# Columns of h by transposing transfers, and routing at tile 11, in a GNN and mixture-of-experts kernel

### What is the reference?

```
a2 = (adj + adj.T) / 2 + I;  a2 = d^-1/2 a2 d^-1/2, d = row sums   # 2048 x 2048
x = x + (adj @ a2) @ layernorm(x)
h = layernorm(x) * gamma + beta
shared = silu(h @ q(sw1).T) @ q(sw2).T                           # q: ternary, scale per row
top, gate = argmax, max of softmax(h @ router.T)                 # one expert per token
routed = gate * (silu(h @ q(ew1[top]).T) @ q(ew2[top]).T)
out = x + shared + routed
```

### What does the change do?

The columns of h come from DMA transfers that transpose on the way, from the DRAM scratch for shared tiles and from the gathered rows in SBUF for routed tiles; TensorE's transposes and ScalarE's copies are gone. There are six column buffers, four of them in memory that z held; gathered rows have two slots instead of four. Logits run five tiles ahead. The routing arithmetic stands at tiles 11 to 13. First product 0 waits for the shared weights alone, and its PSUM banks are others. TensorE reads the expert number of the next tile halfway through the first product of the present one. Small work (router parts, scale turn, silu table, gate store) is moved.

```diff
-RING = 4
+RING = 6
 AHEAD = RING - 1
+ROUTE_TILE = 12
...
-        ht = [work[:, 8192:9216], work[:, 9216:10240], zf[:, 4 * D:5 * D].bitcast(F16), zf[:, 5 * D:6 * D].bitcast(F16)]
-        hrow = work[:, 10240:12288].rearrange("p (b n) -> p b n", b=2)
-        SLOTS = 4
+        ht = [zf[:, r * D:(r + 1) * D].bitcast(F16) for r in range(4)] + [work[:, 8192:9216], work[:, 9216:10240]]
+        SLOTS = 2
...
-        ps_ht = bank[6][:, :].bitcast(F16)
-        ps_h = [[bank[0], bank[1]], [bank[2], bank[3]]]
-        ps_y = [bank[4], bank[5]]
+        ps_h = [[bank[4], bank[5]], [bank[0], bank[1]]]
+        ps_y = [bank[2], bank[3]]
...
+            def load_shared(n):
+
+                if n >= RING:
+                    sp.wait_ge(m1_ok, n - RING + 1)
+                    sp.wait_ge(r_ok, n - RING + 1)
+                elif n >= 4:
+                    sp.wait_ge(ln_seq, 5 * 14 + 6)
+                    sp.wait_ge(x1_stored, 16 * NT // 2)
+                else:
+                    sp.wait_ge(p2_step, 2 * NT + 2 * n + 2)
+                sp.wait_ge(h_stored[n % 2], 16 * (n // 2) + 16)
+                sp.dma_start(columns_of(n), h_dram[n * P:(n + 1) * P, :], transpose=True).then_inc(ht_in[n % RING], 16)
+
+            def load_routed(n):
+                sp.wait_ge(hrow_got[n % SLOTS], 16 * ((n - NT) // SLOTS) + 16)
+                sp.wait_ge(m1_ok, n - RING + 1)
+                sp.dma_start(columns_of(n), hslot[n % SLOTS], transpose=True).then_inc(ht_in[n % RING], 16)
...
+            for n in range(2):
+                load_shared(n)
+            macro(2, MACROS - 1, False)
...
+            for n in range(4, RING):
+                load_shared(n)
+            for n in range(RING, NT):
+                load_shared(n)
+                next_base(n - RING + 2)
+            for n in range(NT - RING + 2, NT):
+                next_base(n)
+
+            for n in range(NT, NT + 3):
+                load_routed(n)
...
+            for n in range(NT, TILES - 1):
+                load_scale(n, n % 2)
+                if n + 3 < TILES:
+                    load_routed(n + 3)
...
-            def columns(n, r, used):
-
-                act.wait_ge(tr2_ok, n + 1)
-                if used is not None:
-                    act.wait_ge(m1_ok, used)
-                nc.scalar.activation(ht[r], ps_ht, ACT.Copy).then_inc(ht_ok, 1)
...
+            shared_tile(0, 0, [], [(route, 0), (norm_parts, 0, 12), (turn_s2, 2, 2 * CHUNKS), (norm_parts, 1, 12)])
+            shared_tile(1, 1, [2], [(route, 1), (norm_parts, 2, 12), (norm_parts, 0, 14)])
+            shared_tile(2, 0, [4], [(route, 3), (norm_parts, 1, 14)])
+            shared_tile(3, 1, [6], [(route, 5), (norm_parts, 2, 14)])
...
-            def rows_to_columns(n, r, shared):
-                if shared:
-                    pe.wait_ge(hrow_in[r % 2], slot_count(n, r % 2) + 16)
-                    rows = hrow[:, r % 2, :]
-                else:
-                    pe.wait_ge(hrow_got[r], (n - NT - r) * 4 + 16)
-                    rows = hslot[r]
-                if not (isinstance(n, int) and n == 0):
-                    pe.wait_ge(ht_ok, n)
-                for k in range(2 * DB):
-                    last = nc.tensor.transpose(ps_ht[:, k * P:(k + 1) * P], rows[:, k * P:(k + 1) * P], ident[:, :])
-                last.then_inc(tr2_ok, 1)
...
+            def columns_in(n):
+                pe.wait_ge(ht_in[n % RING], 16 * (n // RING) + 16)
+
+            def first_product(n, u, ahead=None):
+
+                b, nxt = n % 2, None
+                columns_in(n)
+                if n >= 2:
                     pe.wait_ge(pre_ok, 2 * n - 2)
                 for f in range(FB):
+                    if f == FB // 2 and ahead is not None:
+                        nxt = load_unit(ahead)
...
+            pe.wait_ge(x1_ok, Y_GROUPS[2][0])
+            pe.wait_ge(wt_ok, SHARED_CHUNKS)
+            first_product(0, 0)
+            pe.wait_ge(r3_ok, 1)
             pe.wait_ge(wt_ok, 2 * CHUNKS)
...
+            logits(0)
             pe.wait_ge(x1_ok, NT - 2)
...
+            first_product(1, 0)
+            logits(1)
             pe.wait_ge(x1_ok, NT)
...
+            second_product(0, 0)
+            logits(2)
...
+            u, before_u = load_unit(NT), 0
+            for n in range(NT, TILES):
+                nxt = first_product(n, u, n + 1 if n + 1 < TILES else None)
+                second_product(n - 1, before_u)
+                u, before_u = nxt, u
+            second_product(TILES - 1, before_u)
```

More of the change, by code:

```diff
@@ L101, in build @@
         zf = zreg[:, :].bitcast(F32)
-        xg_z = zf[:, 0:4 * D].rearrange("p (t d) -> p t d", d=D)
         s2bc = zf[:, 7 * D:9 * D].rearrange("p (b d) -> p b d", b=2)
@@ L118, in build @@
         h1hl = work[:, 4096:8192].rearrange("p (b h n) -> p b h n", b=2, h=2)
-        ht = [work[:, 8192:9216], work[:, 9216:10240], zf[:, 4 * D:5 * D].bitcast(F16), zf[:, 5 * D:6 * D].bitcast(F16)]
-        hrow = work[:, 10240:12288].rearrange("p (b n) -> p b n", b=2)
-        SLOTS = 4
+        ht = [zf[:, r * D:(r + 1) * D].bitcast(F16) for r in range(4)] + [work[:, 8192:9216], work[:, 9216:10240]]
+        xg_z = raw[:, :, :].rearrange("p b (t d) -> p (b t) d", d=D)
+        SLOTS = 2
         gb = sb("gb", [P, 2, D], F32)
@@ L130, in build @@
         part = [v.rearrange("p (h n) -> p h n", h=2) for v in part]
-        hslot = [hb[:, 0, :], hb[:, 1, :], hrow[:, 0, :], hrow[:, 1, :]]
+        hslot = [hb[:, 0, :], hb[:, 1, :]]
         ident = sb("ident", [P, P], F16)
@@ L185, in build @@
         tacc = late([ROUTED_TILES])[0:1, :]
-        rtr = late([DB, E])
+        rtr = s2t.rearrange("p (d e) -> p d e", e=E)
         assert taken[0] <= 2 * NT * D // 2
         zero_row = xb[:, :, :].rearrange("p b d -> p (b d)")[:, 0:BASE_W]
-        lane_no = zf[:, 0:2 * D].bitcast(F16).rearrange("p (l t) -> p l t", t=NT)
-        lane_hot = zf[:, 2 * D:4 * D].bitcast(F16).rearrange("p (l t) -> p l t", t=NT)
+        lane_no = work[:, 10240:12288].rearrange("p (l t) -> p l t", t=NT)
+        lane_hot = zf[:, 4 * D:6 * D].bitcast(F16).rearrange("p (l t) -> p l t", t=NT)
         taken[0] = 6 * D
@@ L272, in build @@
         pads_stored = sem("pads_stored")
-        hrow_in = [sem("hrow_in0"), sem("hrow_in1")]
+        ht_in = [sem(f"ht_in{i}") for i in range(RING)]
         s2_in = [sem("s2_in0"), sem("s2_in1")]
@@ L278, in build @@
         out_stored = [sem("out_stored0"), sem("out_stored1")]
-        tr2_ok = sem("tr2_ok")
-        ht_ok = sem("ht_ok")
         m1_ok = sem("m1_ok")
@@ L321, in build @@
         EARLY_CHUNKS = ROUNDS * EARLY + 2 * EARLY_W1
+        SHARED_CHUNKS = EARLY_CHUNKS + 4 * STEPS
         S2_FROM = (CHUNKS - 32, 0, 0)
@@ L425, in _, with columns_of @@
             sp.wait_ge(z_acc, 1)
+            def columns_of(n):
+                return ht[n % RING].rearrange("p (k t) -> p k t", t=P)
+            def load_shared(n):
[13 more added lines that the diff above has]
+                sp.dma_start(columns_of(n), hslot[n % SLOTS], transpose=True).then_inc(ht_in[n % RING], 16)
             for g in range(3):
@@ L428, in _ @@
                 macro(g, m0, g == 0)
-                with sp.Fori(m0 + 1, m0 + NT // STEPS) as m:
+                with sp.Fori(m0 + 1, m0 + NT // STEPS - (g == 2)) as m:
                     macro(g, m, False)
+            for n in range(2):
+                load_shared(n)
+            macro(2, MACROS - 1, False)
             for b in range(2):
@@ L434, in _ @@
                              ).then_inc(xz_in[b], 16)
-            def load_shared(n, b):
-                sp.wait_ge(h_stored[b], slot_count(n, b) + 16)
-                sp.dma_start(hrow[:, b, :], h_dram[ds(n * P, P), :]).then_inc(hrow_in[b], 16)
             def load_base(n, b):
@@ L443, in load_base @@
                 sp.dma_start(base_t[:, b, 0:D], x1_dram[ds(n * P, P), :]).then_inc(base_in[b], 16)
-            for b in range(2):
-                sp.wait_ge(tr_ok, 2 * CHUNKS - 1 + b)
-                load_shared(b, b)
+            for n in range(2, 4):
+                load_shared(n)
             sp.wait_ge(s2_stored[1], 64)
@@ L452, in _, with next_base @@
                 load_base(b, b)
[L453 to L468, removed]
+            def next_base(n):
+                sp.wait_ge(y_stored[n % 2], 16 * (n // 2))
+                load_base(n, n % 2)
+            for n in range(4, RING):
+                load_shared(n)
+            for n in range(RING, NT):
+                load_shared(n)
+                next_base(n - RING + 2)
[3 more added lines that the diff above has]
+                load_routed(n)
             sp.wait_ge(unit_ok, 1)
@@ L473, in _, with load_scale @@
             sp.wait_ge(s2_stored[2], 64)
[L474 to L478, removed]
+            def load_scale(n, b):
+                u = sp.value_load(unit[0:1, ds(n, 1)], min_val=0, max_val=UNITS - 1)
+                sp.wait_ge(y_ok, n - 1)
```

(208 more changed lines are left out.)

### What did one profiled run look like?

One profiled execution on the slowest core, in us unless ns is written; L12 is line 12 of the kernel. 1 busy time (PEld: TensorE's weight loads), 2 busy tenths in 40 slices (PEclk: granted clock), 3 DMA queues, 4 the chain that ended last, 5 costly groups with the idle time before them and its releaser, 6 DMA issues.

```text
span 763.7 us, 17679 instructions
## 1 busy us (share of the span) xinstructions
PE 690.0 (90%) x5737; PEld 413.7 (54%) x5738; DVE 491.3 (64%) x1071; ACT 426.5 (56%) x764; POOL 201.8 (26%) x195
## 2 busy tenths in 40 slices
PE   0989999989999999999877688999988999999996
PEld 0334444545544554444333376877765767777773
DVE  4878948546665556788788676766674555455554
ACT  2666639859987676676376544343444343434341
POOL 1233300000000000476666251610020443434332
PEclk9999999999999999999999889999999999999998
DMA  8999923416558777775655635354346554434431
GB/s 352 417 416 421 396 89 126 143 63 194 186 186 271 281 255 268 206 229 158 234 194 192 234 98 180 102 175 152 102 134 85 156 146 122 138 128 127 133 109 35
DMA packets 55586, 145.70 MB, mean 191 GB/s; under 512 B 8814, under 2 KB 8814, under 8 KB 51440
## 3 DMA queue, kind: packets, MB, share of 16 engines
q1 hardware_dynamic: 41792, 115.64, 44.7%
q0 software_dynamic: 6960, 20.99, 8.6%
q10 hardware_dynamic: 6784, 8.42, 3.6%
HBM read 127.69 MB, written 19.16 MB: 192 GB/s over the span
## 4 chain that ended last, share of the span: by engine, by line
PE 64%; DVE 12%; DMA 12%; issue 6%; ACT 4%; ACTq 1%; DVEq 1%; SPq 0%; POOL 0%; POOLq 0%
PE bank L1452 17%; PE bank L1476 15%; PE bank L1315 9%; PE bank L1317 9%; PE bank L1316 9%; DMA region<-in_adj_t 5%; DMA work<-in_w 3%; PE bank L1349 2%; PE bank L1439 2%; DVE work L1026 2%; DMA work<-in_adj_t 2%; ACT junk L693 1%; DVE work L1093 1%; DVE region L1121 1%; PE bank L1336 1%
## 5 line engine op out<-in xcount | busy, mean ns | idle before, releaser
L1476 PE MATMUL bank<-region,work 128*128 (+1 forms) x624 | 141.3, 379 | 6.6 <-DVE work L1175 4.9
L1452 PE MATMUL bank<-work,region 128*128 128x128 f16 x1984 | 120.3, 223 | 5.8 <-ACT work L817 3.9
L1452 PEld LDWEIGHTS bank<-work,region 128*128 (+1 forms) x1984 | 116.5, 100 | 12.3 <-issue 5.3
L1315 PE MATMUL bank<-zreg,work 128*128 (+1 forms) x256 | 99.1, 387 | 16.1 <-DVE work L1093 13.8
L817 ACT ACTIVATE work<-bank 128x1024 f16<-128x1024 f16 x31 | 31.7, 1023 | 126.7 <-PE bank L1439 105.3
L1175 DVE SCALAR_TENSOR_TENSOR work<-work 128x512 f16<-128x512 f32 x78 | 58.1, 747 | 67.1 <-ACT work L830 67.1
L1317 PE MATMUL bank<-zreg,work 128*128 (+1 forms) x256 | 99.1, 387 | 0.0
L1316 PE MATMUL bank<-zreg,work 128*128 (+1 forms) x256 | 99.0, 387 | 0.0
L1476 PEld LDWEIGHTS bank<-region,work 128*128 128x128 f16 x624 | 58.4, 98 | 74.9 <-DVE work L1175 4.8
L1315 PE MATMUL bank<-region,work 128*128 128x512 f16 (+1 forms) x192 | 74.0, 386 | 23.1 <-DVE region L946 23.1
L534 POOL TENSOR_TENSOR rb<-rb,power 128x2 f32<-128x2 f32 x16 | 17.1, 1069 | 272.1 <-DVE rb L1087 272.1
(11 more groups left out here) (162 smaller groups left out, 1056.0 us busy)
## 6 DMA issues: line engine op xcount, KB each, us to landing
work<-in_w SPq DMA_DIRECT2D x62, 512.0 KB, 3.8
region<-in_adj SPq DMA_DIRECT2D x16, 1024.0 KB, 10.8
region<-in_adj_t SPq DMA_DIRECT2D x16, 1024.0 KB, 7.5
work<-in_adj_t SPq DMA_DIRECT2D x32, 384.0 KB, 4.1
zreg<-s_scratch SPq DMA_DIRECT2D x39, 256.0 KB, 3.6
xb<-in_w SPq DMA_DIRECT2D x10, 512.0 KB, 3.3
zreg<-in_x SPq DMA_DIRECT2D x4, 1024.0 KB, 9.6
h_scratch<-hb POOLq DMA_DIRECT2D x16, 256.0 KB, 3.4
```

The source lines that it names most:

```text
L1315: nc.tensor.matmul(dst, a_hi, b_hi, start=start, stop=False, skip_group_check=True)
L1452: last = nc.tensor.matmul(ps_h[b][f // 4][:, (f % 4) * P:(f % 4 + 1) * P], w, ht[r][:, c:c + P], start=(f % 4 == 0 and d == 0 and h == 0), ...
L1476: last = nc.tensor.matmul(ps_y[b][:, :].rearrange("p (d c) -> p d c", d=DB), h1hl[:, b, h, f * P:(f + 1) * P], w, start=(f == 0 and h == 0 ...
```

### How fast was the old version?

| what | value |
|---|---|
| median time of three runs | 766.95 us (762.51 to 838.85) |
| profiled execution, its own time | 765.31 us |
| its span | 763.7 us |
| TensorE matmul busy | 690.0 us, 90% of the span |
| VectorE busy | 491.3 us, 64% |
| ScalarE busy | 426.5 us, 56% |
| TensorE busy in 560 to 640 us | 73.93 of 80 us |
| TensorE busy in 640 to 763.7 us | 115.52 of 123.70 us |
| a routed tile's first and second product in the chain of waits | 3.57 and 3.62 us |
| 16 DMA engines in 640 to 763.7 us | 36% busy, 112 GB/s |

### What did the forecast say?

TensorE was taken to set the end of the feed-forward half. Gains of 17.5 (transposes) + 2 (routed issue) + 8 (earlier start) + 2 (logits' wait) = 29.5 us turn 766.95 into about 737 us, range 722 to 758.

### Faster or slower?

The edit cost 4.4% of the run time.

| what | before | after |
|---|---|---|
| median of ten runs each | 765.68 us | 800.02 us |
| ratio after to before, 95% interval | | 1.0444 [1.0404, 1.0484] |
| span of the profiled execution | 763.7 us | 794.9 us |
| TensorE matmul busy | 690.0 us (90%) | 693.2 us (87%) |
| ScalarE busy | 426.5 us | 390.0 us |

One execution of each kernel (838.85 and 2468.76 us) counts as slow and is left out of the ratio. The last row, read from TensorE's timelines, locates the loss; tiles are counted from 0. The second half starts 8.6 us earlier and is 5.0 us ahead at tile 5. Six tiles later it is 11.8 us behind; at tile 18 it is 18.8 us behind, at tile 38 31.5 us. So 16.8 us are lost in shared tiles 5 to 11, 7 us around the first routed tiles, and 12.7 us evenly over the routed ones: from tile 18 to 38 one takes (776.66 - 610.72) / 20 = 8.30 us, before 7.66 us.

What follows compares the result with a forecast made beforehand.

Steps and rivals of the forecast that it cites:

- The step that failed: Feed-forward half: the ring of six column buffers hides any transposing transfer that keeps under a tile's 7.2 us.
- Transposes taken away: Feed-forward tiles: eight transposes of h on TensorE's chain, 0.45 us per tile, come off; 17.5 us over 39 tiles.
- Reads moved inside the products: Routed tiles: up to 0.30 us of issue, now loaded inside the product, put at 0.1 us per tile, 2 us gained.
- An earlier start of the second half: Start of feed-forward half: first product starts once shared weights are in; 8 of 10 us of waits and slow clock gained.
- The wait of the logits for VectorE: Start of feed-forward half: of the logits' 2.65 us wait, 2 us counted as gain.
- Earlier routing: Handover to routed tiles: still hangs on a store of 4.59 us and a load of 5.23 us; no gain.
- The wait of some 4 us that was forecast at tile 16: Handover to routed tiles: TensorE again waits some 4 us for columns, as SyncE issues a load ahead of the transposing transfer.
- The rival, transfers that pace the tiles: 39 serial transposing transfers of about 8.5 us pace the tiles, giving about 788 us; slower by over 2%, chance 0.12.

### Why was the prediction wrong?

**The main cause** is where the transposing loads stand in SyncE's stream, which issues in order. They need only a free buffer and their rows. But for shared tiles they stand behind loads of x1 that wait for the store of an earlier tile, and for routed tiles the loads of the experts' scales stand behind them. Three moves of order, with nothing else changed, brought the kernel from 1.0444 of the time before to 1.0088: four fifths of the loss. Putting the shared tiles' transposing loads ahead of the x1 loads alone gave 782.84 us, putting the routed ones behind one more scale load alone 790.48 us, from 800.02 us; both together, with the store of the gates moved behind tile 15, gave 771.0 us, where the kernel before took 762.46 us beside it.

**The step that failed** was that six column buffers hide any transposing transfer shorter than a tile's 7.2 us. The transfers are shorter: some 1.25 us of issue, and medians of 3.1 to 4.9 us to landing. But a buffer hides only the time by which its load is issued early, and the loads were issued late. TensorE waited 37.8 us for columns, and the products behind most of those waits ran at a lower clock (5.36 us instead of 3.73 after one of 3.61 us, with 0.67 of full speed granted on average; the mean granted clock was 0.83 from 600 to 620 us, around the wait of 7.50 us, and 1.00 from 640 to 700 us).

**Transposes taken away, counted as a gain of 17.5 us.** On shared tiles right in size: once the loads were issued in time, a shared tile fell from 7.67 to 7.23 us. On routed tiles wrong: there 0.45 us of transposes had stood in front of TensorE's read of the expert number. With the transposes gone and the reads in their old place, 0.46 us of waiting for the reads appears per tile, 9.1 us over 20 tiles. That the transposes had covered the reads fits both numbers; no run took the reads away to show it. Part may be the reads themselves: TensorE's 46 reads took 15.1 us in all in the kernel before (longest 0.54) and 19.8 us there (longest 1.06).

**Reads moved inside the products, counted as a gain of 2 us.** Wrong in sign. From the start of a first product to the start of the second product behind it 3.8 to 5.0 us passed in routed tiles without a wait for columns, against 3.57 us for the first product before. Reading ahead of the products cost as much: 769.72 us against 771.0 us, both with the three moves of order.

**An earlier start of the second half, counted as a gain of 8 us.** First product 0 did start 8.6 us earlier, and ran 3.74 us instead of 6.22; second product 0 then waited 5.58 us for VectorE and ran 6.33 us instead of 3.61, and the logits of tile 4 waited 4.80 us for columns. At tile 5 the kernel was 5.0 us ahead. The wait of the logits for VectorE shrank from 2.65 to 0.62 us, as forecast (2 us).

**Earlier routing, counted as no gain.** The wait of some 4 us that was forecast at tile 16, the first routed one, came, as 6.29 us: the store on its path took 10.90 us behind the store of the gates, against 4.59 us before. The wait of 7.50 us at tile 18 was not foreseen: its rows are gathered into one of two slots only after all shared tiles are stored.

**The rival, transfers that pace the tiles.** It named a slower kernel, for a reason that is half true: 39 transposing transfers of some 8.5 us, one after the other, would pace the tiles. Their medians were 3.1 to 4.9 us. But on routed tiles a ring through gather, transposing load, scale load, output, scatter and the next gather took some 16.6 us for two tiles (8.30 us each). Order closed it: with one more scale load ahead of each transposing load a routed tile took 7.82 us. Transposing made it long: with plain transfers in the old order, the transposition left out, a routed tile took 7.57 us and the kernel 780.4 us; the issue on SyncE fell from 1.26 to 0.50 us and its reading of an expert number, behind it, from 0.78 to 0.27 us. So the order is the cause that was worth most, and not the only one that would do; no run joined the moves of order with plain transfers. In the shared tiles plain transfers hardly helped: TensorE waited 15.3 us for columns instead of 17.3.

**Still open** is the 0.9% that the kernel with the three moves of order loses against the one before. Against the forecast it is more: of some 63 us between forecast and result, the moves of order took away 27, and the rest is put down to its places by the trace alone. That shows waits for columns at tiles 4, 13, 16 and 18 (5.1, 2.7, 3.2 and 8.3 us), for VectorE at the start (6.1 us), and routed tiles of 8.05 us with the reads in them, against 7.66; none of these was taken away by itself.

### What carries over to other kernels?

When work moves from a compute engine to transfers, list, in the order in which the issuing engine has them, what each transfer waits for; a prefetch buffer is worth only what the slowest wait ahead of its load leaves. Follow a load's wait back until it reaches the load itself a few tiles earlier: such a ring, divided by the tiles that it serves, is a second bound beside the compute engine's busy time. And before counting a removed instruction as a gain, ask what wait it may have been covering.

### What did the runs show of the hardware?

- A transposing transfer of 128 by 1024 float16 kept SyncE 1.24 us in issue from DRAM and 1.26 us from SBUF, the plain one 0.36 and 0.50 us; from SBUF to SBUF it landed in a median of 3.1 and 4.2 us (two destinations) against 2.3 and 2.7 us, from DRAM in 4.9 and 4.0 us against 4.7 and 3.5. The Trainium skill, in "Advanced Engine Details and Errata", section "X-Bar Transpose (TRN2)", says that transposing transfers are as fast as regular ones. From DRAM the trace comes near that; from SBUF, and in issue, it does not, and the measurement decides.
- SyncE's reading of one number behind such an issue took a median of 0.78 us, and 0.27 us behind plain transfers.
- A store of 8 KB in 2,048 pieces of 4 bytes took 10.4 us to land, a store of 256 KB issued behind it on the same queue 10.90 us instead of some 2.8, and two gathers issued on GpSimd meanwhile 12.6 and 11.8 us, against 5.6 and 4.3 with the small pieces stored later.
- A read of one number by TensorE in the middle of a product left gaps of 0.24 to 0.82 us between its halves in seven routed tiles; in the others that waited for no columns the product took 0.3 to 0.6 us longer without one.
